# The indirect gathers of a fused model take 126 partitions instead of 128

**Profile.** One profiled execution on the slowest core, in us unless ns is written; L12 is line 12 of the kernel. 1 busy time (PEld: TensorE's weight loads), 2 busy tenths in 40 slices (PEclk: granted clock), 3 DMA queues, 4 the chain that ended last, 5 costly groups with the idle time before them and its releaser, 6 DMA issues.

```text
span 4528.4 us, 48146 instructions
## 1 busy us (share of the span) xinstructions
PE 2159.1 (48%) x12672; PEld 1871.0 (41%) x12672; DVE 1851.1 (41%) x10580; ACT 1129.1 (25%) x3475; POOL 1936.4 (43%) x2052
## 2 busy tenths in 40 slices
PE   7453463634536354363634635446263552734323
PEld 5343353534425344353533534335253452633323
DVE  4444343533335333454424534335353343543333
ACT  1122131221313113132221322213122241321213
POOL 0334535244443445434355253453534545344555
PEclk8666666666657666576666667667576675766566
DMA  1112212122221222212222121221211212122222
GB/s 74 52 45 60 76 54 74 46 67 69 64 68 50 67 60 73 67 48 63 59 75 74 43 73 53 67 80 49 75 48 58 80 57 76 42 65 64 75 75 76
DMA packets 108722, 287.35 MB, mean 63 GB/s; under 512 B 33728, under 2 KB 40224, under 8 KB 108192
## 3 DMA queue, kind: packets, MB, share of 16 engines
q0 software_dynamic: 98304, 268.57, 20.6%
q1 hardware_dynamic: 10144, 15.45, 1.0%
HBM read 281.81 MB, written 2.06 MB: 63 GB/s over the span
## 4 chain that ended last, share of the span: by engine, by line
another core or an unknown queue 36%; DVE 26%; issue 18%; PE 16%; ACT 4%; DVEq 0%; DMA 0%; SPq 0%; ACTq 0%
PE ps L425 14%; DVE s_ring L1177 6%; DVE s_i L1083 3%; DVE s_h L1042 2%; DVE s_s L1072 2%; ACT s_diag L854 2%; DVE s_bpos L1102 1%; DVE s_nmx L980 1%; DVE s_best L1097 1%; PE ps L430 1%; DVE s_ga L1184 1%; ACT s_prob L772 1%; DVE s_gb L1186 1%; DVE s_xd L1177 1%
## 5 line engine op out<-in xcount | busy, mean ns | idle before, releaser
L377 POOL DMA_INDIRECT s_ring<-rows,s_idx x2048 | 1936.2, 945 | 2575.5 <-DVE s_idx L1159 1242.2
L425 PE MATMUL ps<-s_ring,s_diag 126*126 126x128 f32 x4096 | 688.7, 336 | 514.1 <-ACT s_diag L854 264.5
L425 PEld LDWEIGHTS ps<-s_ring,s_diag 126*126 126x126 f32 x4096 | 654.3, 250 | 546.3 <-issue 272.8
L854 ACT ACTIVATE s_diag<-s_w_tok,s_val 126x126 f32<-126x126 f32 x2048 | 611.1, 389 | 91.7 <-remote 40.8
L1177 DVE CUSTOM_DVE_ANT_0 s_ring<-s_ring,ps 126x128 f32<-126x128 f32 x2048 | 454.7, 283 | 174.4 <-issue 164.5
L425 PE MATMUL ps<-s_w_moe,s_hidT 128*126 128x128 f32 x2048 | 317.9, 304 | 316.0 <-ACT s_hidT L807 198.5
L425 PEld LDWEIGHTS ps<-s_w_moe,s_hidT 128*126 128x126 f32 x2048 | 303.3, 216 | 353.0 <-ACT s_hidT L807 212.6
L425 PE MATMUL ps<-s_w_pk,s_qhT 64*126 64x128 f32 x1024 | 123.9, 416 | 580.7 <-DVE s_i L1083 367.9
L1042 DVE SCALAR_TENSOR_TENSOR s_h<-ps,s_wmoe,s_h 126x128 f32<-126x128 f32 x1024 | 288.0, 344 | 254.6 <-remote 143.9
L425 PEld LDWEIGHTS ps<-s_w_pk,s_qhT 64*126 64x126 f32 x1024 | 107.1, 308 | 600.0 <-DVE s_i L1083 377.6
L807 ACT ACTIVATE s_hidT<-ps 128x504 f32<-128x504 f32 x256 | 149.7, 589 | 787.0 <-PE ps L425 361.4
(11 more groups left out here) (134 smaller groups left out, 2508.7 us busy)
## 6 DMA issues: line engine op xcount, KB each, us to landing
s_ring<-rows,s_idx POOLq DMA_INDIRECT x2048
s_patches<-patches SPq DMA_DIRECT2D x16, 294.0 KB
s_w_moe<-pack_moe SPq DMA_DIRECT2D x1, 4128.0 KB, 15.7
out<-s_y SPq DMA_DIRECT2D x32, 63.0 KB
s_h<-txt SPq DMA_DIRECT2D x16, 77.0 KB
s_w_pk<-pack_pk SPq DMA_DIRECT2D x1, 1032.0 KB, 18.3
s_w_at<-pack_at SPq DMA_DIRECT2D x1, 777.5 KB, 6.3
s_w_tok<-pack_tok SPq DMA_DIRECT2D x1, 742.0 KB, 4.4
```

The source lines that it names most:

```text
L377: pool.indirect_dma_start(ring[:, k % SLOTS, r, :], None, rows, bass.IndirectOffsetOnAxis(ap=idx[:, k // HQ, col:col + 1], axis=0),).then_ ...
L425: return pe.matmul(out_, lhsT, rhs, start=start, stop=stop)
L854: last = act.activation(diag[:, k % 2, r, :], ident[0:S, 0:S], ACT.Copy, scale=val[:, k % 2, r:r + 1])
```

**Timings so far.**

| what | us |
|---|---|
| execution without the profiler, two runs | 2762.45 and 2766.03, median 2764.24 |
| span of the profiled execution | 4528.4 |
| busy in the profile: TensorE matmul / weight load | 2159.1 / 1871.0 |
| busy in the profile: POOL / VectorE / ScalarE | 1936.4 / 1851.1 / 1129.1 |
| mean granted TensorE clock in the profile | 0.658 of full speed |

**Task.**

```python
idx = ...                      # (tokens, 8 heads * 8) rows of the table, from product keys
w   = softmax(score)           # per head, over its 8 rows
xd  = einsum("td,tkd->tk", q, w_down_embed[idx])
y   = h + einsum("tk,tkd->td", gelu(xd) * w, w_up_embed[idx])
```

**Patch.** The gathers name partitions 0 to S-1 (S = 126) of the ring and of the indices, where they named all 128. Nothing else is touched.

```diff
                     for r in range(QK):
                         col = (k % HQ) * QK + r
                         pool.indirect_dma_start(
-                            ring[:, k % SLOTS, r, :], None, rows,
-                            bass.IndirectOffsetOnAxis(ap=idx[:, k // HQ, col:col + 1], axis=0),
+                            ring[0:S, k % SLOTS, r, :], None, rows,
+                            bass.IndirectOffsetOnAxis(ap=idx[0:S, k // HQ, col:col + 1], axis=0),
                         ).then_inc(gathered[k % SLOTS].sem, 16)
```

**Effect.** Slower: a run takes 4.0% more time than it did.

| what | before | after |
|---|---|---|
| time without the profiler, us | 2764.24 (2762.45 to 2766.03) | 2875.78 (2875.03 to 2876.54) |
| ratio to before | | 1.0398, interval 1.0381 to 1.0415 |
| span of the profiled execution, us | 4528.4 | 2873.2 |
| POOL busy in the profile, us | 1936.4 | 2056.7 |
| one gather on POOL, median, ns | 946 | 997 |

A forecast was written before the change was run, and what follows sets the result against it. The prediction took POOL's gathers for the bound: 173 + 2,560 + 17 = 2,750 us against 2,764 measured before. With 10 to 15 us saved on the path, 2,752 us was likeliest, range 2,720 to 2,960 us.

The forecast's parts named there:

- the rival: DMA split of each gather: 14 engines of 9 rows, up to 1,064 ns, 3,006 us, about 2,885 if half fixed; four in ten.
- the main line: Gathers on POOL: two rows of 128 less save 10 to 15 us, giving 2,752 us; within 2% had chance 0.51.
- The bound: POOL's gathers bound a plain execution, one starting every 1.25 us; long waits in the profile belong mostly to the profiled execution.
- The sum from instruction spacing: POOL never waiting, before the change: 173 + 2,560 + 17 = 2,750 us, against 2,764 measured.
- The step that failed: POOL's gather work: 15 ns saved each if proportional to rows, nothing if fixed; a third to a half taken, 10 to 15 us.

**Why the prediction was wrong.**

**The outcome.** The prediction held a time just below the old one, 2,752 us, for the likeliest, and the kernel became slower by 111.5 us, to 2875.8 us. That lies within the stated range of 2,720 to 2,960 us, but on the side of the rival and not of the main line. Gathering 126 rows instead of 128 made each gather instruction on GpSimd 51 ns longer (median 997 ns after 946 ns), and 2,048 of them follow one another almost without waits for other engines: 2,048 x 51 ns = 104 us. The means of the instruction, which hold a few slow gathers too, are 1,004 ns, and 951 ns in the run that gathered all 128 rows again after clearing the ring; 2,048 x 53 ns = 109 us, nearly all of the difference.

**The main cause, measured.** It is the split over fewer than all 16 DMA engines. The kernel was also run with gathers of other row counts, leaving out the last tokens' rows where the count is below 126. With 120 rows, which the packets fit as 8 rows on each of 15 engines, no engine had more rows than with 128, and the gather took 984 ns, 38 ns more; the kernel took 2854.0 us. With 98 rows (14 engines of 7) it took 969 ns, 36 ns more than with 112 rows (16 engines of 7), 933 ns. So of the 51 ns, 38 ns are the price of leaving engines out, and the other 13 ns fit the ninth row: one row per engine was 946 - 933 = 13 ns with 16 engines and (997 - 969) / 2 = 14 ns with 14 engines.

**The bound was right.** The prediction took the gathers on GpSimd for the bound in a plain execution, though the stretched profile showed more than 1,700 us of waits of that engine for others. The unstretched profile of the kernel that gathers 128 rows and clears the ring bears it out: about 6 us of such waits, and a gather every 1.25 us. The sum from instruction spacing, 2,750 us, came 14 us short of the measured 2764.24 us.

**The step that failed.** The prediction scaled a gather's time by the number of rows: two rows of 128 less would save between nothing and 15 ns, and it took 10 to 15 us off the kernel for that. This term came out as a cost of 51 ns a gather. GpSimd's time did not go by the rows in all. With 120 rows it was longer than with 128, and with 98 rows (969 ns) longer than with 112 (933 ns). In this kernel what counts is the rows on each engine, and whether all 16 engines take part. Measured so, two rows less on 128 save nothing: 126 is 14 x 9, so each working engine got a row more.

**The rival that was named had the right split and a wrong price.** The prediction named 14 engines of 9 rows as the way to a slower kernel, gave it four chances in ten, and got 2,885 us for it if half of the work were fixed. The packets after, 28 of 4 KB and 14 of 1 KB in each gather, show this split. The Trainium skill (DMA: Bandwidth & Descriptors, "Why a DMA increments its semaphore by 16 and not by 1") says that the largest number up to 16 that divides the outermost sizes of both sides, such as a tile's partitions, sets how many engines share a transfer, with an exception for some direct copies. The packet sizes in this case's traces agree with that rule for the indirect gathers: they fit 126 rows as 14 x 9, 120 as 15 x 8, 112 as 16 x 7 and 98 as 14 x 7. The price was put down to the ninth row, at 946 / 8 = 118 ns or half of it, and a row is only 13 ns; that the sum came near is chance, for the larger part of the cost, the 38 ns of the uneven split, was not in the reckoning.

**Not the transfers.** On the mean of the 16 engines the gathers' packets filled 32.5% of the span after, and 34.0% in the run with all 128 rows and a cleared ring, so the DMA engines had less to do for their time and not more. Even if the same 14 engines had carried all of it, they would have been full for about 37% of the span, by an estimate from the 32.5%. VectorE's wait for gathered rows grew from 364.2 us in that run to 509.7 us, as the engines behind a slower GpSimd wait longer.

**What stays open.** What GpSimd does in the 36 to 38 ns is not settled. Gathers that leave engines out have extra packets of 4 to 16 B: 2 with 15 engines of 8 rows (16 B each), 4 with 14 engines of 7 rows (16 and 12 B, twice) and 6 with 14 engines of 9 rows (16, 16 and 4 B, twice). The sizes fit 4 B for each row of a working engine, sent to each engine that is left out, so such an engine seems to get placeholders in place of rows. Whether making them is what takes the time is not shown, and the price did not grow from 2 extra packets to 4. Every row count here that left engines out was also not a multiple of 16, so the two are not told apart. No split over fewer than 14 engines was tried, nor 14 engines of 8 rows.

**What to carry to other kernels.**

Where GpSimd issues one gather after another without waits, the time from one start to the next, times the count, is most of the kernel's time (here 2,048 x 1.25 us = 2,560 of 2,764 us), and the trace gives both even where the span is stretched. Before trimming a gather to the partitions in use, see whether the new count still spreads evenly over 16 engines: here 128 rows (16 x 8, two of them padding) took 946 ns and 126 rows (14 x 9) took 997 ns, so the padding was the cheaper. Rows that save time are those that take a row off every engine and keep all 16 in use, as going to 112 rows did (13 ns), and even that is little beside the 933 ns that remain.

**What the runs showed of the hardware.**

- A gather of fewer rows can take longer: 120 rows 984 ns against 946 ns for 128, and 98 rows 969 ns against 933 ns for 112.
- The price of a split that leaves engines out is nearly the same with one left out (38 ns, at 8 rows on each of the others) and with two (36 ns, at 7 rows).
- A row of 1 KB on every engine costs GpSimd about 13 to 14 ns: 13 ns for the eighth row on 16 engines, and 28 ns for the eighth and ninth together on 14 engines, the second of which opens a third packet. So most of the 946 ns does not depend on the rows: eight rows account for about 8 x 13 = 104 ns of it, by an estimate from these two steps.
